# Convolution by six products for four outputs instead of four for two, and a reordered first layernorm

**Profiler page.** One profiled execution on the slowest core, in us unless ns is written; L12 is line 12 of the kernel. 1 busy time (PEld: TensorE's weight loads), 2 busy tenths in 40 slices (PEclk: granted clock), 3 DMA queues, 4 the chain that ended last, 5 costly groups with the idle time before them and its releaser, 6 DMA issues.

```text
span 4616.3 us, 57129 instructions; the slowest of 8 cores (4606.9 to 4616.3 us)
## 1 busy us (share of the span) xinstructions
PE 4354.7 (94%) x20743; PEld 1986.9 (43%) x21157; DVE 1848.0 (40%) x3523; ACT 545.5 (12%) x1089; POOL 4.2 (0%) x11
## 2 busy tenths in 40 slices
PE   3899999889999999999999999999899999999994
PEld 2444444444444444444444444444344444344442
DVE  5444444559655554554555555555200000101002
ACT  5200000346001010010010010010000000000001
POOL 0000000000000000000000000000000000000000
PEclk7899999999999999999999999999999999999997
DMA  5233333437344444444444444444656555676654
GB/s 184 79 114 114 116 113 114 133 113 240 123 137 140 144 142 134 143 143 137 141 146 134 143 143 134 143 142 137 202 169 169 166 169 163 175 217 181 180 151 171
DMA packets 255181, 685.82 MB, mean 149 GB/s; under 512 B 25398, under 2 KB 33718, under 8 KB 244022
## 3 DMA queue, kind: packets, MB, share of 16 engines
q1 hardware_dynamic: 241484, 641.29, 46.6%
q10 hardware_dynamic: 13424, 40.85, 2.5%
HBM read 625.94 MB, written 56.10 MB: 148 GB/s over the span
## 4 chain that ended last, share of the span: by engine, by line
PE 90%; DMA 4%; DVE 3%; issue 2%; ACT 1%; SPq 0%; DVEq 0%; POOLq 0%; another core or an unknown queue 0%; ACTq 0%
PE bank L517 26%; PE bank L569 24%; PE bank L305 14%; PE bank L491 7%; PE bank L502 6%; PE bank L496 6%; DMA hring<-dn_s 3%; PE bank L458 2%; DVE st L633 1%; PE bank L389 1%; PE bank L325 1%; PE bank L524 1%; PE bank L281 1%; DMA hw<-qk_s 1%; DMA xw<-xs 0%
## 5 line engine op out<-in xcount | busy, mean ns | idle before, releaser
L517 PE MATMUL bank<-xln,usb 128*128 128x512 bf16 x5390 | 1195.8, 379 | 7.3 <-DVE usb L903 1.3
L517 PEld LDWEIGHTS bank<-xln,usb 128*128 128x128 bf16 x5504 | 538.5, 98 | 650.9 <-issue 1.8
L569 PE MATMUL bank<-hid1g,hring 128*128 128x512 bf16 x2692 | 606.5, 380 | 24.0 <-DMA hring<-dn_s 20.9
L569 PE MATMUL bank<-hid0g,hring 128*128 128x512 bf16 x2693 | 603.1, 380 | 15.0 <-DMA hring<-dn_s 12.0
L971 DVE COPY ffn<-bank 128x512 bf16<-128x512 bf16 x64 | 27.2, 424 | 1126.2 <-PE bank L589 1126.2
L569 PEld LDWEIGHTS bank<-hid1g,hring 128*128 128x128 bf16 x2752 | 267.1, 98 | 344.6 <-issue 33.7
L569 PEld LDWEIGHTS bank<-hid0g,hring 128*128 128x128 bf16 x2752 | 267.4, 98 | 332.3 <-issue 18.4
L305 PE MATMUL bank<-vt,raw 128*128 128x512 bf16 x1504 | 361.2, 380 | 4.0 <-DVE gsum L650 2.4
L305 PE MATMUL bank<-vt,gsum 128*128 128x512 bf16 x1506 | 360.4, 379 | 1.6
L901 DVE TENSOR_TENSOR usb<-rawb 128x512 bf16<-128x512 bf16 x344 | 145.5, 423 | 477.6 <-DMA rawb<-gu_s 296.2
L491 PE MATMUL bank<-sx,rawa 128*128 128x512 bf16 x1344 | 322.8, 380 | 3.9 <-DVE sx L801 1.9
(11 more groups left out here) (133 smaller groups left out, 2685.6 us busy)
## 6 DMA issues: line engine op xcount, KB each, us to landing
hring<-dn_s SPq DMA_DIRECT2D x640, 256.0 KB, 2.8
rawb<-gu_s SPq DMA_DIRECT2D x258, 512.0 KB, 3.7
rawa<-gu_s SPq DMA_DIRECT2D x172, 512.0 KB, 5.0
raw<-conv_s SPq DMA_DIRECT2D x192, 384.0 KB, 3.3
rawb<-gu_s SPq DMA_DIRECT2D x86, 544.0 KB, 5.3
hid_d<-hstage ACTq DMA_DIRECT2D x43, 512.0 KB, 2.7
xw<-xs SPq DMA_DIRECT2D x9, 2048.0 KB, 10.4
xh<-xs SPq DMA_DIRECT2D x16, 1024.0 KB, 8.5
```

Source lines behind the costliest of these rows:

```text
L517: m = pe.matmul(bank[:, :], u2(n, quad)[:, k * 128:(k + 1) * 128], rhs[:, 4 * i + k, :], start=(i == 0 and k == 0), stop=False)
L569: i = pe.matmul(B[dc % 2][:, :], w[:, ti * 128:(ti + 1) * 128], hch(t, k), start=(k == 0), stop=False)
```

**Timings so far.**

| what | value |
|---|---|
| time, median of 3 runs (lowest to highest) | 4621.06 us (4618.6 to 4626.75) |
| span of the profiled execution, slowest core (fastest core) | 4616.3 us (4606.9) |
| busy: TensorE / weight loads / VectorE / ScalarE | 94% / 43% / 40% / 12% |
| convolution matmuls in the chain that ended last (L305) | 14% of the span |
| input-transform matmuls in that chain (L281) | 1% |
| layernorm statistics in that chain (L633) | 1% |
| granted TensorE clock, mean over the span | 0.979 |

**Computes.**

```python
h = layernorm(x)                         # per token, over 4096 features
y = conv_general_dilated(h, conv_w, window_strides=(1,), padding='SAME') + conv_b   # 3 taps, 4096 -> 3*1024
q, k, v = split(y, 3)                    # then heads, attention in blocks of 128, wo, proj
x = x + layernorm(attention(q, k, v))
x = x + layernorm(ffn(layernorm(x)))     # gate, up, silu, down, each with a low-rank term
```

**Patch.** The convolution now gets four neighbouring outputs from six products (points 0, infinity, 1, -1, and two further ones), so a core has 256 groups of four outputs instead of 512 pairs, and each weight chunk is multiplied with 256 columns instead of 512, six times instead of four. Two products use plain weights; the other four use combinations that ScalarE (three multiplications by constants) and VectorE (three additions of twice the width) make. A load of weights holds 8 feature chunks (4 before), so there are 96 loads instead of 192. Two products share one PSUM bank, six banks serve two chunks in turn, and the combination of the products to outputs takes two ScalarE operations and eight VectorE operations, where it was one and four. In the input stage the windows hold 31 groups of four (the first 8), three buffers hold the rows of x, one copy takes both feature chunks of a bank, and VectorE's statistics of the next window stand between the copies of this one. The weights of the heads get semaphores of their own.

```diff
+QW = 31
+Q0 = 8
+NPT = 6
+BW = NPT * QW
-CJ = 8
+CJ = 4
+JD = DC // CJ
+JE = JD * 128
...
 def pe_input_transform(pe):
...
                 for q in range(2):
                     dc = 2 * k + q
-                    i = pe.matmul(bank[:, q * 4 * WP:q * 4 * WP + 4 * n],
+                    i = pe.matmul(bank[:, q * BW:q * BW + NPT * n],
                                   xb[w % 2][0:rows, dc * 128:(dc + 1) * 128],
-                                  band[0:rows, 0:4 * WP].rearrange("p (i t) -> p i t", t=WP)[:, :, 0:n],
+                                  band[0:rows, 0:BW].rearrange("p (i t) -> p i t", t=QW)[:, :, 0:n],
                                   start=True, stop=True)
...
 def pe_conv(pe):
...
-                for m, src in ((0, w4[:, 0]), (3, w4[:, 1]), (1, u4[:, 0]), (2, u4[:, 1])):
-                    if m == 1:
-                        pe.wait_ge(S["gs"], n + 1)
-                    for d in range(4):
-                        dc = j * 4 + d
-                        i = pe.matmul(bank[m][:, :], src[:, d, :], vt[:, m, dc, :],
-                                      start=(dc == 0), stop=(dc == DC - 1))
+                for m, src in ((0, w3[:, 1]), (1, w3[:, 0]), (2, u4[:, 0]), (3, u4[:, 1]),
+                               (4, u4[:, 2]), (5, u4[:, 3])):
+                    if m == 2:
+                        pe.wait_ge(S["gs"], 2 * n + 1)
+                    elif m == 4:
+                        pe.wait_ge(S["gs"], 2 * n + 2)
+                    for d in range(JD):
+                        dc = j * JD + d
+                        i = pe.matmul(conv_bank(cc, m), src[:, d * 128:(d + 1) * 128], vt[:, m, dc, :],
+                                      start=(dc == 0 and m % 2 == 0), stop=(dc == DC - 1), skip_group_check=True)
                 i.then_inc(S["conv"], 1)
...
+    def transform_copy(copy, w, k):
+        q0, n = quads_of(w)
+        return copy(vt[:, :, 2 * k:2 * k + 2, q0:q0 + n].rearrange("p i c t -> p c i t"),
+                    B[k % 8][:, 0:2 * BW].rearrange("p (c x) -> p c x", c=2)[:, :, 0:NPT * n]
+                    .rearrange("p c (i t) -> p c i t", i=NPT))
...
     def v_input(ve):
...
+        for w in range(1, NW):
+            s = st[w % 2][0:rows_of(w)]
+            ve.wait_ge(XW[w % 3], 16 * (w // 3 + 1))
+            v_in_stats(ve, w, range(6))
+            v_transform_out(ve, w - 1, A_DVE_K[0:1])
+            v_in_stats(ve, w, (6,))
+            v_transform_out(ve, w - 1, A_DVE_K[1:2])
+            v_in_stats(ve, w, (7,))
             v_stats_end(ve, "a", w, s)
+            v_transform_out(ve, w - 1, A_DVE_K[2:3])
             v_scale(ve, "a", w, s)
-            if w > 0:
-                v_transform_out(ve, w - 1)
-        v_transform_out(ve, NW - 1)
+            v_transform_out(ve, w - 1, A_DVE_K[3:])
+        v_transform_out(ve, NW - 1, A_DVE_K)
 
     def v_sums(ve, n):
...
+        odd = w3[:, 2:3, :].broadcast_to([128, 2, JE])
...
-        ve.tensor_tensor(u[:, 1, :], w3[:, 0, :], w3[:, 1, :], op=ALU.add).then_inc(S["gs_u"], 1)
+        ve.wait_ge(S["gs_m"], 3 * n + 2)
+        ve.tensor_tensor(u4[:, 2:4, :], u4[:, 2:4, :], w3[:, 0:2, :], op=ALU.add).then_inc(S["gs_u"], 1)
         ve.wait_ge(S["gs_u"], n + 1)
-        ve.tensor_tensor(u[:, 0, :], u[:, 1, :], w3[:, 2, :], op=ALU.add).then_inc(S["gs_p"], 1)
-        ve.wait_ge(S["gs_p"], n + 1)
-        ve.tensor_tensor(u[:, 1, :], u[:, 1, :], w3[:, 2, :], op=ALU.subtract).then_inc(S["gs"], 1)
+        ve.wait_ge(S["gs_m"], 3 * n + 3)
+        ve.tensor_tensor(u4[:, 0:2, :], u4[:, 2:4, :], odd, op=ALU.add).then_inc(S["gs"], 1)
+        ve.wait_ge(S["gs"], 2 * n + 1)
+        ve.tensor_tensor(u4[:, 2:4, :], u4[:, 2:4, :], odd, op=ALU.subtract).then_inc(S["gs"], 1)
+
+    def v_conv_halves(ve, cc):
+        ve.wait_ge(S["cv_t"], 2 * cc + 2)
+        ve.scalar_tensor_tensor(ysum[:, :], conv_pair(cc, 4), PSC, ydif[:, :],
+                                op0=ALU.mult, op1=ALU.add).then_inc(S["cv_s"], 1)
+        ve.wait_ge(S["cv_s"], 2 * cc + 1)
+        ve.scalar_tensor_tensor(ydif[:, :], conv_pair(cc, 4), -PSC, ydif[:, :],
+                                op0=ALU.mult, op1=ALU.add).then_inc(S["cv_s"], 1)
 
     def v_conv_out(ve, cc):
...
+        ve.scalar_tensor_tensor(y[:, 2, :], s1, 0.5, s2, op0=ALU.mult, op1=ALU.add).then_inc(S["cv_z"], 1)
+        ve.wait_ge(S["cv_s"], 2 * cc + 2)
+        ve.scalar_tensor_tensor(y[:, 1, :], d2, 0.5, d1, op0=ALU.mult, op1=ALU.add).then_inc(S["cv_z"], 1)
...
+        ve.scalar_tensor_tensor(s1, s1, 8.0, s2, op0=ALU.mult, op1=ALU.add).then_inc(S["cv_u"], 1)
...
+        ve.scalar_tensor_tensor(d1, d2, 8.0, d1, op0=ALU.mult, op1=ALU.add).then_inc(S["cv_u"], 1)
...
+        ve.scalar_tensor_tensor(y[:, 0, :], s1, 0.25, yend[:, 0:256], op0=ALU.mult, op1=ALU.add).then_inc(S["cv_z"], 1)
...
+        ve.scalar_tensor_tensor(y[:, 3, :], d1, 0.25, yend[:, 256:512], op0=ALU.mult, op1=ALU.add).then_inc(S["cv_z"], 1)
...
     def v_conv(ve):
         for cc in range(CC3):
             for j in range(CJ):
                 v_sums(ve, cc * CJ + j)
-                if j == 2 and cc > 0:
+                if cc > 0 and j == 1:
+                    v_conv_halves(ve, cc - 1)
+                if cc > 0 and j == 2:
                     v_conv_out(ve, cc - 1)
...
             sc.activation(xb[w % 2][0:r, :], xw[w % 3][0:r, :], AF.Identity, bias=s[:, 53:54],
                           scale=s[:, 52:53]).then_inc(S["a_ap"], 1)
-            if w > 0:
-                s_transform_out(sc, w - 1)
-        s_transform_out(sc, NW - 1)
+            s_transform_out(sc, w, A_ACT_K[0:7])
+            if w + 1 < NW:
+                s_sqrt(sc, "a", w + 1, st[(w + 1) % 2][0:rows_of(w + 1)])
+            s_transform_out(sc, w, A_ACT_K[7:])
+
+    def s_multiples(sc, n):
+        w3, u4 = raw[n % RAW_SLOTS], gsum[n % SUM_SLOTS]
+        sc.wait_ge(RS[n % RAW_SLOTS], 16 * (n // RAW_SLOTS + 1))
+        if n >= SUM_SLOTS:
+            sc.wait_ge(S["conv"], n - SUM_SLOTS + 1)
+        sc.mul(u4[:, 2, :], w3[:, 1, :], 4.0).then_inc(S["gs_m"], 1)
+        sc.mul(u4[:, 3, :], w3[:, 0, :], 4.0).then_inc(S["gs_m"], 1)
+        sc.mul(w3[:, 2, :], w3[:, 2, :], 2.0).then_inc(S["gs_m"], 1)
...
     def s_conv(sc):
+        sc.wait_ge(S["cb"], 2)
         for cc in range(CC3):
-            sc.wait_ge(S["conv"], (cc + 1) * CJ)
-            if cc > 0:
-                sc.wait_ge(S["cv_z"], cc)
-            sc.activation(ta[:, :], B[4 * (cc % 2) + 1][:, :], AF.Identity,
-                          bias=biasb[:, cc:cc + 1]).then_inc(S["cv_t"], 1)
+            for j in range(CJ):
+                s_multiples(sc, cc * CJ + j)
+                if cc > 0 and j == 1:
+                    s_conv_out(sc, cc - 1)
+        s_conv_out(sc, CC3 - 1)
```

More of the change, by code:

```diff
@@ L32 @@
 NW = 9
-WP = 57
-XROWS = 8 * 2 * WP + 128
+QW = 31
+Q0 = 8
+XROWS = 4 * (Q0 + QW * (NW - 2)) + 128
+NPT = 6
+BW = NPT * QW
+PSC = 2.0 / 15.0
 A_ACT = (0, 2, 4, 5, 6)
@@ L40 @@
 A_DVE_K = [k for k in range(16) if k % 8 in A_DVE]
-CJ = 8
+CJ = 4
+JD = DC // CJ
+JE = JD * 128
 RAW_SLOTS = 4
+HW_SLOTS = 4
 SUM_SLOTS = 3
@@ L64 @@
 O_SUM = 192512
-O_T = 198656
+O_RAWS = (180224, 98304, 104448, 110592)
+O_SUMS = (116736, 186368, 194560)
+O_T = 124928
+O_XW = (131072, 147456, 186368)
 POOL = 202752
@@ L88, with quads_of, rows_of @@
 J_LOADS = tuple(DC * 11 + 11 * (J_DC[g] + 3) for g in range(4))
-def pairs_of(w):
-    return WP * w, min(WP, 512 - WP * w)
+def quads_of(w):
+    return (0, Q0) if w == 0 else (Q0 + QW * (w - 1), QW)
+def rows_of(w):
+    return 48 if w == 0 else 128
 def build_nc():
@@ L121, in build_nc @@
     biasb = sb("biasbuf", [128, 64], F32)
-    band = sb("bandbuf", [128, 4 * WP + 128], BF16)
+    band = sb("bandbuf", [128, BW + 128], BF16)
+    cbias = sb("cbias", [128, 2 * CC3], F32)
     id_b = sb("id_b", [128, 128], BF16)
@@ L145, in build_nc @@
     xqkv = [xq, xk, xv]
-    xw = [carve(f"xw{i}", O_X + i * 16384, [128, D], F32) for i in range(2)]
+    xw = [carve(f"xw{i}", o, [128, D], F32) for i, o in enumerate(O_XW)]
     xb = [carve(f"xb{i}", O_X + 32768 + i * 8192, [128, D], BF16) for i in range(2)]
[L148 to L151, removed]
+    raw = [carve(f"raw{i}", O_RAWS[i], [128, 3 * JE], BF16).rearrange("p (g e) -> p g e", g=3)
+           for i in range(RAW_SLOTS)]
+    gsum = [carve(f"gsum{i}", O_SUMS[i], [128, 4 * JE], BF16).rearrange("p (g e) -> p g e", g=4)
+            for i in range(SUM_SLOTS)]
+    ysum = carve("ysum", O_T, [128, 512], F32)
+    ydif = carve("ydif", O_T + 2048, [128, 512], F32)
+    yend = carve("yend", O_T + 4096, [128, 512], F32)
+    hw = [carve(f"hw{i}", O_RAW + i * 3072, [128, 1024], BF16) for i in range(HW_SLOTS)]
     qh = carve("qh", 0, [128, 8 * 1024], BF16).rearrange("p (c t) -> p c t", t=1024)
@@ L157, in build_nc @@
     pj = carve("pj", 65536, [128, 64 * 512], BF16).rearrange("p (f k c) -> p f k c", f=8, k=8)
-    hw = [carve(f"hw{i}", O_RAW + i * 3072, [128, 1024], BF16) for i in range(RAW_SLOTS)]
```

(180 more changed lines are left out.)

33 lines of the change are left out of this document (14 added, 19 removed).

**After the run.** Change in run time: -4.5%.

The changed kernel takes 4416.02 us (median of 4 runs, 4415.31 to 4420.03), the kernel before 4623.91 us beside it: a ratio of 0.9547, 95% interval 0.9525 to 0.957. The forecast was 4435 us, in a range of 4405 to 4495.

A forecast was written before the change was run, and what follows sets the result against it. The prediction took TensorE to stay the bound of the convolution, with VectorE very near its limit. From 4621 us it took 161 for the convolution and 30 for the input stage and added 5 for stalls: 4435 us, range 4405 to 4495.

The forecast's parts named there:

- A matmul of 256 columns at half the pitch, its weight load hidden: Convolution on TensorE: 4608 matmuls of 256 columns at 109 ns, loads hidden, take 502 us instead of 663, 161 us less.
- 5 us for stalls: Convolution: 5 us added to the forecast time for stalls, because VectorE comes very near its limit.
- VectorE near the limit, but not over it: Convolution: VectorE needs 19.8 us of the 20.9 us per chunk of output features, so TensorE stays the bound.
- The way to no gain, wide or broadcast additions at half rate: Convolution: additions of 2.2 us each make VectorE need some 32 us a chunk, time about 4690 us; chance of slower 0.05.
- 30 us from the input stage: Input stage: with statistics beside the copies, a window takes some 10.3 us instead of about 13; 30 us less over nine windows.

**Why the prediction was right, and where it was too small.**

The measured time was 4416 us, 19 us under the forecast of 4435 us and inside its range. The main cause of the gain is the convolution: 4608 matmuls of 256 columns, one every 109 ns, take the place of 3072 of 512 columns, one every 215.7 ns, and TensorE is busy in nearly all of both. That is 157 of the 202 us between the two profiled executions (664.5 to 507.6 us). The convolution keeps its length whatever the input stage does: it took 507.3 us in the changed kernel with the old input order, and 662.9 us in the kernel before with the new order. The shorter input stage gives 47 us (first convolution matmul at 99.6 instead of 147.0 us), and the part after the convolution took 2 us more. That last part has the same code in all kernels here but for the semaphores and banks of the heads, and it took from 3798.1 to 3807.0 us on their slowest cores, so a few us of the whole time say little about a change. The forecast fell short by 17 us in the input stage, and that is nearly all of its error.

- **A matmul of 256 columns at half the pitch, its weight load hidden: right.** The forecast had 109 ns and 502 us for 4608 of them. The trace shows 108.9 to 109.05 ns, at a granted clock of 1.00, with weight loads busy 179 of 200 us beside a TensorE that is never idle. The Trainium skill, page "TensorE: Matmul & The Clock Gate", section "Back-to-back issue gap", gives N / 2.4 + 2.5 ns as the gap of an isolated matmul of N columns at full clock, from which one estimates 109.2 ns for 256 columns and 215.8 for 512; the traces agree, in a stream, with 108.9 and 215.7. For a stream of loads and matmuls of 512 columns the same section of the Trainium skill states about 131 ns; the kernel before measured 215.7.
- **5 us for stalls: right in size, in part by luck.** They were kept because VectorE would be near its limit. The 507.6 us measured are 5.8 us more than 4608 x 108.9 ns, but most of that lies at the start and not in VectorE's steady pace. TensorE waits 2.9 us there for the first combinations, since ScalarE begins its multiplications only at 99.52 us, when the input stage has ended. The 32 matmuls behind this wait then took 5.32 us and not 3.66, at a granted clock of 0.67. Together that is 4.6 of the 5.8 us.
- **VectorE near the limit, but not over it: right.** The forecast had 19.8 us of work and gaps for VectorE in the 20.9 us that TensorE needs for a chunk of 128 output features (there are 24). When one wide addition was done twice, 5.3 us more a chunk, the kernel took 4509 us and each chunk 4.1 us longer, so 1.2 us had been free: VectorE fills 19.7 us. That the sum came out so close is partly luck: the wide additions took 1.225 us for an expected 1.2, and four of the six short output operations 0.72 to 0.78 us for an expected 0.4, yet in a row they start only 0.5 to 0.6 us apart.
- **The way to no gain, wide or broadcast additions at half rate: did not happen.** They took 1.225 to 1.23 us with the broadcast operand and without, 541 to 546 ns more than the 684 of half the width. The Trainium skill, page "VectorE: DVE Perf Modes", section "What auto-detection actually checks", says that an operation gets the two-per-cycle mode when every tensor is 16-bit with step one; these rows fit that, since the operands are bf16 and the broadcast repeats whole rows.
- **30 us from the input stage: the term that was too small; it gave 47 us.** The forecast said rightly that statistics, normalization and copies follow one another before, and that the statistics run beside the rest after, but took 13 us a window before and 10.3 after. The traces have 14.9 and 9.45. The 13 was added up from seven of the eight statistics (4.23 us, where all eight take 4.83), 3.80 us of normalization and 4.86 us of copies. It put the end of the statistics at nothing: aggregation, root, reciprocal and scale take 1.6 us, from 71.65 to 73.26 us in one window of the kernel before, in which ScalarE cannot start the next normalization. The 10.3 leaves 1.6 us for TensorE's start beside normalization and copies, and ScalarE waited 0.81 us for it. The seven steps between full windows are 5.5 us shorter each, for 2.7 forecast, and the first window starts 4.5 us earlier, which makes 43 of the 47 us; the rest lies behind the last normalization, 9.9 us instead of 14.2. With only the old order put back, the kernel took 4443 us and the first convolution matmul came 32 us later; with only the new order put into the kernel before, it took 4583 us and that matmul came 28 us earlier. So the order is the main part. What the small first window and the wide copies bring was not tried alone.
- **The third buffer.** With two buffers for the rows of x the stage ended 7 to 11 us later, but the kernel took 4417.2 us, not measurably more; the part behind the convolution was shorter in that run. Why was not tried.

**What to carry to other kernels.**

Where TensorE is the bound and has no gaps, as here, fewer columns in all are time, even if the matmuls get shorter and more numerous, as long as the weight loads stay hidden and the engine that makes the combined weights still fits into the shorter chunk: count its work with the gaps between dependent operations, because those are not free room. In a stage where several engines pass a window on to each other, follow the loop from one window to the next through all of them in the timeline; the distance between two like instructions is the period, and a sum of the long durations leaves out the short operations between them, here 1.6 us a window. Placing the next window's first work into the waits of this one was worth more to the stage than a further buffer, 28 to 32 us against 7 to 11.

**What the runs showed of the hardware.**

A VectorE operation that writes 256 bf16 elements at every fourth place took 723 to 784 ns, where one that wrote 256 f32 in a row took 408 to 449 ns; whether the step or the type makes the difference was not tried. These durations overlap, as three lines of the convolution show:

```profile
300.40 0.72 DVE L704 SCALAR_TENSOR_TENSOR xk<-ysum 128x256 bf16<-128x256 f32 x1
300.92 0.78 DVE L706 SCALAR_TENSOR_TENSOR xk<-ydif 128x256 bf16<-128x256 f32 x1
301.50 0.45 DVE L708 SCALAR_TENSOR_TENSOR ysum<-ysum 128x256 f32<-128x256 f32 x1
```

The second starts 0.52 us behind the first and the third 0.58 us behind the second, so a sum of mean durations overstates what VectorE needs. ScalarE's copies of the kernel before show the same: twenty take 5.11 us in a row, at a mean duration of 439 ns.

After a wait of 2.9 us at the start of the changed convolution, TensorE's next 32 matmuls took 5.32 us and not 3.66, at a granted clock of 0.67 in that stretch.
